# Two transformer blocks on eight cores: another order of up, down, norm and gate work in the first MLP

### Which function is being tuned?

```python
# x: (2, 512, 144); two blocks, 16 heads of width 9, float32
def block0(x, c):
    sh_msa, sc_msa, g_msa, sh_mlp, sc_mlp, g_mlp = jnp.split(silu(c) @ ada_w + ada_b, 6, axis=1)
    h = modulate(layer_norm(x, ln1_w, ln1_b), sh_msa, sc_msa)
    x = x + g_msa[:, None, :] * attention(h, wq, wk, wv, wo, wo_b)
    h = modulate(layer_norm(x, ln2_w, ln2_b), sh_mlp, sc_mlp)
    h = gelu(h @ fc1_w + fc1_b, approximate=False) @ fc2_w + fc2_b   # 144 -> 576 -> 144
    return x + g_mlp[:, None, :] * h

def block1(x, c):          # modulation from its own weights
    h = modulate(ln(x), sh_msa, sc_msa)
    q, k, v = split_heads(h @ w_qkv + b_qkv)
    x = x + g_msa[:, None, :] * (softmax(q @ k.T * hd ** -0.5) @ v @ w_proj + b_proj)
    xn = modulate(ln(x), sh_mlp, sc_mlp)
    cw = top2_softmax(xn @ w_gate)                     # 4 experts
    eo = gelu(xn @ w1[e] + b1[e]) @ w2[e] + b2[e]      # all four computed
    return x + g_mlp[:, None, :] * sum_e(cw[e] * eo[e])
```

### Which lines change?

Half 0's tail products of up no longer follow all main products: the fifth main and tail product come last. In half 1 the mains come first and the tails accumulate onto them, in the same order. The down products of tile 1 are issued ahead of half 1's up products, and the third norm's transposes of half 0 ahead of the down products of tiles 2 and 3. On VectorE the third norm's first half is normalised before the last modulation columns are computed, and its tails behind them. On GpSimd the eleven gate products come in parts of 4, 4 and 3, where they came as 6 and 5, and the last part stands between the two halves of the third norm. The fillers behind the third norm stand otherwise (2 and 2 become 4). ScalarE's gelu waits for three products of a half, then one more each.

```diff
@@ -59,6 +59,8 @@
 PROJ_BANK = (7, 5, 3)
 UP_BANK = ((0, 1, 2), (4, 7, 2))
 DOWN_BANK = (0, 1, 3, 2)
+
+UP_ORDER = (0, 2, 1, 3)
 KQ1_BANK = (7, 6, 5, 4, 7, 7, 7, 7)
 EX1_BANK, QM1_BANK = 4, 6
 PV1_BANK, TOK1_COL = (7, 7, 0, 1), 2 * P
@@ -423,16 +425,19 @@
             rstd_of(1, 0)
             tails_normalised(1, 0)
             pool.wait_ge(ln[1]["zr"], TU)
-            for i in range(GATED0, GATED0 + 6):
+            for i in range(GATED0, GATED0 + 4):
                 gate_products(i)
             pool.wait_ge(ln[1]["zr"], TU)
             rstd_of(1, 1)
             tails_normalised(1, 1)
             pool.wait_ge(ln[1]["zr"], T)
-            for i in range(GATED0 + 6, GATED):
+            for i in range(GATED0 + 4, GATED0 + 8):
                 gate_products(i)
             rstd_of(2, 0)
             tails_normalised(2, 0)
+            pool.wait_ge(ln[2]["zr"], TU)
+            for i in range(GATED0 + 8, GATED):
+                gate_products(i)
             rstd_of(2, 1)
             tails_normalised(2, 1)
             pool.wait_ge(s["qk_ev"], 2 * T)
@@ -547,7 +552,7 @@
 
                     act.wait_ge(a0["pv"], NGRP - 2)
                 for m in range(0, NM0 - 1, 2):
-                    act.wait_ge(s["fc1_mm"], NM0 * u + (m + 2 if u else 4 + m // 2))
+                    act.wait_ge(s["fc1_mm"], NM0 * u + 3 + m // 2)
                     act.activation(hm0[:, u, m:m + 2, :], ps[:, UP_BANK[u][m // 2], :].rearrange("p (m s) -> p m s", m=2),
                                    ACT.Gelu).then_inc(s["gelu"], 1)
                 act.wait_ge(s["fc1_mm"], NM0 * (u + 1))
@@ -775,21 +780,21 @@
             residual_ffn(0)
             tile_sums(2, 0)
             tile_variance(2, 0)
-            columns(3)
-            modulation(3)
             residual_ffn(1)
             tile_sums(2, 1)
             tile_variance(2, 1)
             variance_eps(2, 0)
+            normalise(2, 0)
+            columns(3)
+            modulation(3)
+            tails(2, 0)
             residual_ffn(2)
             tile_sums(2, 2)
-            normalise(2, 0)
             tile_variance(2, 2)
             residual_ffn(3)
             tile_sums(2, 3)
             tile_variance(2, 3)
             variance_eps(2, 1)
-            tails(2, 0)
             normalise(2, 1)
             tails(2, 1)
 
@@ -1094,25 +1099,21 @@
                 last.then_inc(s["proj_mm"], 1)
 
 
+            def up_main(u, ms):
+                pe.wait_ge(ln[1]["h"], u + 1)
+                for m in ms:
+                    r = P if m < NM0 - 1 else R0
+                    mm(ps[0:r, UP_BANK[u][m // 2], SU * (m % 2):SU * (m % 2 + 1)], w1_m[:, m * P:m * P + r], hT[:, u, :],
+                       start=(m % 2 == 0), stop=False, skip_group_check=True)
+
             def up_tails(u, ms):
 
                 pe.wait_ge(ln[1]["r"], u + 1)
                 for m in ms:
                     r = P if m < NM0 - 1 else R0
                     g = RG * (m // 2)
-                    last = mm(ps[0:r, UP_BANK[u][m // 2], SU * (m % 2):SU * (m % 2 + 1)], w_tail[g:g + KT_, W_FC1 + m * P:W_FC1 + m * P + r],
-                              hR[g:g + KT_, u, :], start=(u == 1 and m % 2 == 0), stop=(u == 0), tile_position=(g, 0), skip_group_check=True)
-                    if u == 0:
-                        last.then_inc(s["fc1_mm"], 1)
-
-            def up_main(u, ms):
-                pe.wait_ge(ln[1]["h"], u + 1)
-                for m in ms:
-                    r = P if m < NM0 - 1 else R0
-                    last = mm(ps[0:r, UP_BANK[u][m // 2], SU * (m % 2):SU * (m % 2 + 1)], w1_m[:, m * P:m * P + r], hT[:, u, :],
-                              start=(u == 0 and m % 2 == 0), stop=(u == 1), skip_group_check=True)
-                    if u == 1:
-                        last.then_inc(s["fc1_mm"], 1)
+                    mm(ps[0:r, UP_BANK[u][m // 2], SU * (m % 2):SU * (m % 2 + 1)], w_tail[g:g + KT_, W_FC1 + m * P:W_FC1 + m * P + r],
+                       hR[g:g + KT_, u, :], start=False, stop=True, tile_position=(g, 0), skip_group_check=True).then_inc(s["fc1_mm"], 1)
 
             def down(t):
                 u = t // TU
@@ -1176,27 +1177,30 @@
             transpose_last_heads0(1)
             up_main(0, range(1, 2))
             project_last_heads0(1)
-            up_main(0, range(2, NM0))
+            up_main(0, range(2, NM0 - 1))
             pe.wait_ge(s["wf_in"], 48)
-            up_tails(0, (0, 2, 4, 1, 3))
+            up_tails(0, UP_ORDER)
+            up_main(0, range(NM0 - 1, NM0))
+            up_tails(0, (NM0 - 1,))
             transpose_main(1, 1)
             transpose_tails(1, 1)
             pe.wait_ge(s["gated"], GATED0)
             pe.wait_ge(s["ones_h"], 1)
             down(0)
-            up_tails(1, (0, 2, 4, 1, 3))
-            up_main(1, range(NM0))
             down(1)
+            up_main(1, range(NM0 - 1))
+            up_tails(1, UP_ORDER)
+            up_main(1, range(NM0 - 1, NM0))
+            up_tails(1, (NM0 - 1,))
+            transpose_main(2, 0)
+            transpose_tails(2, 0)
             down(2)
             down(3)
             pe.wait_ge(s["wq1_in"], 16)
             pe.wait_ge(s["wt1_in"], 16 * TU)
-            transpose_main(2, 0)
-            transpose_tails(2, 0)
-            keep_warm(7, 2)
             project_main(1, 0)
             project_tails(1, 0)
-            keep_warm(7, 2)
+            keep_warm(7, 4)
             transpose_main(2, 1)
             transpose_tails(2, 1)
             keep_warm(7, 3)
```

### What did one profiled run look like?

One profiled execution on the slowest core, in us unless ns is written; L12 is line 12 of the kernel. 1 busy time (PEld: TensorE's weight loads), 2 busy tenths in 40 slices (PEclk: granted clock), 3 DMA queues, 4 the chain that ended last, 5 costly groups with the idle time before them and its releaser, 6 DMA issues.

```text
span 156.6 us, 4030 instructions; the slowest of 8 cores (150.1 to 156.6 us)
## 1 busy us (share of the span) xinstructions
PE 133.7 (85%) x1167; PEld 74.7 (48%) x1167; DVE 93.8 (60%) x257; ACT 78.8 (50%) x149; POOL 62.8 (40%) x191
## 2 busy tenths in 40 slices
PE   5689986876988898879898799989987898769993
PEld 2255642332333333534445356664444576329882
DVE  0495588767699999894545252074989852242611
ACT  3422425779788788586830401216367974511400
POOL 7282878864453322234018880044078220021100
PEclk9999999999999999999999955699999999999999
DMA  4978201101011111013960002500000000000000
GB/s 87 219 167 279 84 31 38 23 19 29 17 27 29 19 25 31 17 25 90 281 65 32 26 19 75 226 2 4 0 2 0 4 0 4 0 2 4 0 2 19
DMA packets 7429, 7.93 MB, mean 51 GB/s; under 512 B 5364, under 2 KB 6154, under 8 KB 7118
## 3 DMA queue, kind: packets, MB, share of 16 engines
q1 hardware_dynamic: 7408, 7.68, 18.9%
HBM read 6.55 MB, written 0.07 MB: 42 GB/s over the span
## 4 chain that ended last, share of the span: by engine, by line
PE 46%; POOL 12%; issue 12%; DVE 11%; DMA 9%; ACT 4%; SPq 3%; DVEq 0%; POOLq 0%; ACTq 0%
DMA b_row<-in_b 6%; PE ps L1351 3%; PE ps L1051 3%; PE ps L1112 3%; DVE nmx L743 3%; PE ps L1316 3%; SPq L295 3%; PE ps L1029 3%; DMA X<-in_x 3%; PE ps L1261 3%; PE ps L885 3%; ACT arena L536 2%; PE ps L1007 2%; PE ps L910 2%; PE ps L1103 2%
## 5 line engine op out<-in xcount | busy, mean ns | idle before, releaser
L743 DVE TENSOR_REDUCE nmx<-ps 128x2 f32<-128x1024 f32 x32 | 38.3, 1220 | 6.5 <-PE ps L1007 6.2
L536 ACT ACTIVATE arena<-ps 128x512 f32<-128x512 f32 x64 | 34.8, 596 | 8.8 <-PE ps L1029 7.2
L885 PE MATMUL ps<-warm 128*128 128x512 bf16 x69 | 21.0, 408 | 2.2 <-DVE warm L678 1.6
L1051 PE MATMUL ps<-arena,vS 128*32 128x256 f32 x256 | 16.9, 384 | 1.1 <-DVE o_tok L711 0.6
L1029 PE MATMUL ps<-qmT,kqT 64*128 64x256 bf16 x128 | 12.6, 271 | 3.8 <-ACT arena L536 3.8
L365 POOL CAST qk<-nmx 128x2 bf16<-128x2 f32 x32 | 6.1, 192 | 21.2 <-DVE nmx L743 20.8
L314 POOL TENSOR_TENSOR rstd<-ve,minus_half 128x2 f32<-128x2 f32 (+1 forms) x7 | 4.9, 697 | 24.2 <-DVE ve L626 24.2
L1007 PE MATMUL ps<-kqT 64*128 64x512 bf16 x64 | 12.6, 385 | 0.7 <-DVE kqT L703 0.5
L885 PEld LDWEIGHTS ps<-warm 128*128 128x128 bf16 x69 | 6.6, 105 | 9.9 <-issue 7.3
L551 ACT ACTIVATE arena<-ps 128x512 f32<-128x512 f32 x4 | 2.3, 596 | 17.0 <-PE ps L1112 8.7
L1051 PEld LDWEIGHTS ps<-arena,vS 128*32 128x32 f32 x256 | 7.2, 109 | 7.0 <-issue 4.4
(11 more groups left out here) (175 smaller groups left out, 242.5 us busy)
## 6 DMA issues: line engine op xcount, KB each, us to landing
w<-in_w_e SPq DMA_DIRECT2D x1, 1296.0 KB, 8.5
w_m<-in_w SPq DMA_DIRECT2D x1, 1152.0 KB, 6.5
w_m<-in_ada_cols SPq DMA_DIRECT2D x1, 870.0 KB, 9.9
qmT<-qk SPq DMA_TRANSPOSE x32, 2.2
wq_m<-in_wqkv SPq DMA_DIRECT2D x2, 216.0 KB, 8.1
w_tail<-in_w_tails SPq DMA_DIRECT2D x2, 153.3 KB
arena<-in_ada_cols SPq DMA_DIRECT2D x1, 290.0 KB, 5.5
X<-in_x SPq DMA_DIRECT2D x1, 288.0 KB, 4.1
```

Source lines behind the costliest of these rows:

```text
L536: act.activation(prob0[:, g % NPROB, 2 * (n % 2) + hh, 2 * cp:2 * cp + 2, :].rearrange("p c q -> p (c q)"), ps[:, EX_BANK + v % NEX, :], A ...
L743: v.tensor_reduce(nmx[:, k, :], ps[:, b:b + 2, :], AX.X, ALU.max, negate=True).then_inc(a0["m_max"], 1)
L885: mm(ps[:, bank, :], warm[:, 0:P], warm[:, :], start=True, stop=True)
L1051: last = mm(ps[RG * h:RG * (h + 1), PV_BANK[g], 0:SU], vS[:, hg, c, h, :], prob0[:, g % NPROB, h, c, :], start=(c == 0), stop=(c == T - 1) ...
```

### What were the times without the change?

| | |
|---|---|
| time, 3 runs | 160.15 us median (158.35, 160.15, 167.15) |
| profiled execution | 158.18 us |
| its span, slowest core | 156.6 us (cores 150.1 to 156.6) |
| busy: PE, PEld | 133.7 us (85%), 74.7 us (48%) |
| busy: DVE, ACT, POOL | 93.8 (60%), 78.8 (50%), 62.8 us (40%) |
| chain that ended last | PE 46%, POOL 12%, issue 12%, DVE 11%, DMA 9% |

### What was expected?

It took TensorE, nearly gapless, as the bound through its granted clock, waits and queue order. From 160.2 us, waits save 1.1 to 1.4 us; with a core likely still falling it predicted 157.0 us, range 152.3 to 160.2.

### Faster or slower?

The edit saved 3.5% of the run time.

The changed kernel takes 153.03 us (median of 4 runs, 152.18 to 153.38), the kernel before 159.31 us in the same comparison (4 runs, 158.35 to 167.15). The ratio is 0.965, with a 95% interval of 0.958 to 0.973: about 5.5 us faster. All ratios leave out disturbed runs, in which cores lose far more clock (167.15 us here), which is why this one is not quite the quotient of the medians.

A forecast was written before the change was run, and what follows sets the result against it.

The forecast's parts named there:

- the clock decides: Whole kernel, TensorE: besides waits of 1.1 to 1.4 us, granted clock decides; half speed costs the slowest core 5.2 us.
- a core may still fall: First MLP: one core still at half speed sets the time, as the first half's tails hardly move; called the likeliest case.
- with one core still falling the time is 157 to 159 us: Whole kernel: if one core still runs the half-speed stretch, the time is 157 to 159 us; 157.0 us predicted.
- its old length, 5.2 us: Half-speed stretch, 90 to 101 us, after the first half's up and down products: 5.2 us of lost TensorE time.
- The other case, 153.5 us: Whole kernel: all cores keep full clock, 160.2 less 1.3 less about 5, some 153.5 us; 4 chances in 10.
- less idle time spares some cores the fall: First MLP: tile 1's down products between the halves' up products shorten idle time, sparing some cores the half-speed stretch.
- the waits are worth 1.1 to 1.4 us: Off the clock: removing the wait for normalised tiles and the third norm's wait saves 1.1 to 1.4 us together.
- the wait of 0.73 us, counted at 0.7 us: Second norm: four gate products ahead in place of six remove TensorE's idle time for the normalised tiles, 0.7 us.
- The third norm's last leg: Last down product to the second half's modulated tails, 5.8 us: its 0.39 us wait goes, 0.4 us or a little more.
- The last modulation columns: Third norm, VectorE: the columns, 2.2 us, stand between the two halves and fit into the time of the transposes.

### Why was the prediction half right?

**Main cause.** The slowest core runs a stretch of the first MLP at half TensorE clock. It lasted 10.2 us before and lasts 3.4 us after, and TensorE is busy in it, so 3.4 us of the 4.8 us between the two slowest spans (156.6 and 151.8 us) come from there. The change did not keep cores from falling to half clock: in its four runs 14 of 32 core executions lost over 1% of the clock, but none was below 0.986, where the slowest core before shows 0.967. What changed is the work that follows the fall: it was ten 17-row product instructions (3.4 us at half speed) behind the down products of one tile, and is now mostly 128-row work (the down products of a second tile, then the mains). With the down products of tile 1 moved ahead and nothing else, the kernel took 154.75 us against 158.84 us; with half 1's mains put ahead of its tails and nothing else, 154.67 us. Eight filler products on 128 rows behind the first tile's down products, pure extra work, gave 157.29 us against 158.84 us and the short stretch. The same eight on 17 rows gave 162.21 us against 159.06 us, and a half-speed stretch of 13.7 us.

**That the clock decides.** Right. It was read from the difference between a core at 1.000 (150.1 us) and one at 0.967 (156.6 us), and it is where most of the gain came from.

**That a core may still fall, since the first half's 17-row tail products hardly move.** The outcome is right. Two of the three cores that fell in the profiled execution did so at 87.4 and 89.3 us, around the first tile's down products, where the cores before fell between 87.4 and 90.2 us. The third fell at 118.5 us, in the second block. No run changed the first half's tails alone, so that they bring the fall is not shown.

**That with one core still falling the time is 157 to 159 us.** Wrong, and this is the step that failed. A fall was priced at its old length, 5.2 us, as if it were a fixed cost. The new order makes each fall cost 1.7 us, so the kernel runs at 153.0 us with the falls still there. Of the 4 us by which the forecast of 157.0 us is too high, 3.5 us are this term. The other case, 153.5 us (its terms, 160.2 less 1.3 less 5, add up to 153.9 us), named the right time for a wrong reason: it wanted all cores to keep the full clock, and they did not. That the range of 152.3 to 160.2 us holds the measured time is in part luck, since its low end was there for this other case. The sums also start from 160.2 us, the median of three scattered runs, where the comparison gave 159.31 us.

**That less idle time spares some cores the fall.** Right in kind, worth little. With only GpSimd's gate products regrouped, so that TensorE's 0.73 us wait for the normalised tiles was gone, 12 of 48 core executions had a mean clock of 0.967, against 27 of 48 at 0.968 or less before. The time went from 158.84 to 157.38 us with an interval that touches no change (ratio 0.970 to 1.004), since each run had at least one core at 0.967, which on the profiled cores is a stretch of 10.2 us. A wait is not needed for a fall: the slowest core of that kernel fell at 89.5 us, and one core of the kernel before at 87.4 us, with no such wait. A cost that hits now these cores and now others counts until it is gone on all of them. Why one core falls and another does not stays open.

**That the waits are worth 1.1 to 1.4 us.** The sum is about right, its terms are not. Cores that kept the full clock took 150.5 and 150.6 us (medians of 26 and 15 core executions of the kernel before, in two comparisons) and 149.3 us after the change (14), 1.2 us less. But the wait of 0.73 us, counted at 0.7 us, was read on the slowest core alone; on the two fastest cores of that trace TensorE does not have it, and with only the gate products regrouped the cores at full clock gained nothing (150.55 against 150.6 us). The third norm's last leg shrank from 5.8 to 4.4 us, of which 0.5 us moved elsewhere. With that norm's old order put back in the changed kernel, the cores at full clock took 150.0 us (21), 0.7 us more than 149.3 us, where the prediction had 0.4 us or a little more; the whole kernel took 153.92 us, with an interval that overlaps the change's own, so its share is not settled. The rest, some 0.5 us, no run tells apart. The last modulation columns do fit between the halves: TensorE shows no wait ahead of the second half's transposes.

The Trainium skill, page "TensorE: Matmul & The Clock Gate", section "What's actually happening", says that the clock is either 1.2 or 2.4 GHz and that half speed is the default which activity releases. The trace agrees on the two levels: windows inside the stretch show 0.50, those outside 1.00. The section "HAM oscillation — how this bites in real kernels" explains a clock that keeps falling by TensorE waiting for DMA longer than its short bursts of matmuls last. No trace here shows that: the longest wait of TensorE just ahead of a fall on the slowest core is 0.73 us, and with thin fillers added three cores fell at 92.9 to 94.4 us while TensorE ran 17-row products without a gap. What set the length of the stretch was such work too, during which TensorE did not wait at all.

### What carries over to other kernels?

When a core's mean granted clock is below 1, measure how long the half-speed stretch lasts and look at what TensorE does right behind the fall, not only ahead of it. Full-row products put there shortened it in all three ways tried here; products on few rows prolonged it though they look busy. Judge by the slowest core: sparing about half of the cores that fell moved the median by 1.5 us, shortening every fall moved it by 4 us. And read a wait on more than one core before pricing it: one of 0.73 us on the slowest core was missing on the fastest.

### What did the runs show of the hardware?

- The loss comes in steps. The cores' mean clocks lie nearly all at 1.000, 0.989, 0.978, 0.967 and 0.957. In the traces 0.989 is 3.4 us at half speed, 0.978 (one core) two stretches of 3.4 us, 0.967 is 10.2 us and 0.957 is 13.7 us.
- Added work made the median shorter: eight fillers of 128 rows by 512 columns, 2.25 us on the slowest core, lowered it from 158.84 to 157.29 us (the interval of the ratio ends at 1.0005).
- Products on 17 of 128 rows did not bring the clock back as those on 128 rows did. The same eight fillers gave 162.21 us on 17 rows (kernel before 159.06 us) and 157.29 us on 128 rows (kernel before 158.84 us), and the granted clock was 0.50 for 13.7 us against 3.4 us on the slowest cores.
- Products on few rows also let the clock fall while TensorE works without a wait. With the 17-row fillers three cores fell at 92.9 to 94.4 us in unbroken 17-row work, and 47 of 48 core executions lost clock, against 30 of 56 before and 22 of 32 with fillers on 128 rows.
